# Two attention and expert layers on one core: the second bias leaves TensorE, GpSimd's weight splits come earlier, table reads move

### What is the reference?

```python
x = x + attention0(layernorm(x)) ;  t = layernorm(x)
for i in range(8):                                   # layer 0: 256 -> 1024 -> 256
    h = silu(t @ w1[i] + b1[i])
    out = out + (h @ w2[i] + b2[i]) * comb[:, i:i+1]
x = x + out
x = x + attention1(layernorm(x)) ;  t = layernorm(x)
for e in range(8):                                   # layer 1: 256 -> 2 x 672 -> 256
    a, g = split(t @ W1[e] + b1[e])
    out = out + comb[:, e:e+1] * ((a * silu(g)) @ W2[e] + b2[e])
x = x + out
```

### Which lines change?

- The selector matmul, its bf16 bias parts and the steps that made them are gone. In layer 1 the bias is a 113th row under the second weights' first K tile, loaded by DMA and split with the weights; the activation operand has a row of ones (high) and zeros (low) there. In layer 0 the bias is loaded beside the first bias, VectorE multiplies it by the block's gates ahead of time, and the operation that empties the bank adds it.
- GpSimd makes all constants at its start, no longer adds the projection bias (VectorE does, after the softmax), and splits the 12 pieces as they are cast. ScalarE casts them earlier: the last two before the second normalisation instead of between and after its parts; in layer 1 the first two before the first normalisation.
- SyncE no longer waits for each load of the first three experts; ScalarE waits on a semaphore for each part instead. The third expert's load no longer waits for the attention product.
- In layer 0, ScalarE reads its tables between the two activations instead of after them, and VectorE reads them ahead of xT_lo instead of behind it.

```diff
@@ sync: load_expert @@
-                    sp.dma_start(to, src).then_inc(raw_dma[half], 16)
-                    loads[half] += 1
+                    bias = f.bias_row and part == 2
+                    if e < SLOTS:
+                        sp.dma_start(to, src).then_inc(part_in[part], 16)
+                        if bias:
+                            sp.dma_start(w2[f.kh:, 0, :], ffn_w[L][5][e:e + 1, :]).then_inc(part_in[part], 16)
...
-                    if e < SLOTS:
-
-                        sp.wait_ge(raw_dma[half], 16 * loads[half])
-                        there = end // (WORDS[L] // PIECES)
-                        for _ in range(there - handed[0]):
-                            sp.sem_inc(lay[L].first_in, 1)
...
                 for e in range(SLOTS):
-                    if e == SLOTS - 1:
-                        sp.wait_ge(s.av_mm, 8)
-                        if L == 0:
-                            sp.wait_ge(const_done, 2)
-                        load_biases(L)
                     if (L, e) != (1, 0):
                         load_expert(L, e, 0)
@@ gpsimd @@
-                pool.wait_ge(s.conv_in, 48)
-                wait_xn(pool, s, TILES)
-                for g in range(3):
-                    tiles = slice(4 * g, 4 * g + 4)
-                    pool.tensor_tensor(xres[:, tiles, :], xres[:, tiles, :],
-                                       bproj[:, :].unsqueeze(1).to_broadcast([P, 4, C]), ALU.add).then_inc(s.b_added, 1)
@@ scalar: first_high and its places @@
-                        act.wait_ge(s.first_in, q + 1)
+                        there = (1 + (f.bias_row and q % PIECES == 2)) * (q // PIECES + 1)
+                        act.wait_ge(part_in[q % PIECES], 16 * (SLOTS * L + there))
...
+                if L == 1:
+                    act.wait_ge(lay[0].moe_done, 1)
+                    first_high(0, 2)
...
-                first_high(0, 1)
+                if L == 0:
+                    first_high(0, 1)
                 values_out(0)
-                first_high(1, 2)
+                if L == 0:
+                    first_high(1, 2)
                 values_out(1)
                 first_high(2, 3)
                 values_out(2)
+                first_high(3, 4)
                 exponentials(0)
                 exponentials(1)
                 values_out(3)
-                first_high(3, 4)
+                first_high(4, 5)
...
                 attn_out(1)
+                first_high(5, 6)
                 values_out(6)
...
                 values_out(7)
-                first_high(PIECES, PIECES + 2)
+                first_high(6, 8)
                 for j in range(0, 8, 2):
...
                     if j < 4:
-                        first_high(PIECES + 2 + j // 2, PIECES + 3 + j // 2)
+                        first_high(8 + j // 2, 9 + j // 2)
...
+                first_high(10, 12)
                 nc.scalar.activation(table_out[0:BN, 2 * L:2 * L + 1], row_sum[:, 0:1], ACT.Sqrt)
-                first_high(2 * PIECES, 2 * PIECES + 1)
                 deviations(s.var2, 0, s.std2)
-                first_high(2 * PIECES + 1, 2 * PIECES + 2)
                 deviations(s.var2, 1, s.std2)
-                first_high(2 * PIECES + 2, 2 * PIECES + 3)
...
-                first_high(2 * PIECES + 3, 3 * PIECES)
@@ scalar: step @@
                     for j in range(2):
+                        if L == 0 and j == 1:
+                            e_next = expert_of(b + 1)
+                            pieces = piece_range(act, b)
                         act.wait_ge(s.h_mm, f.chunks * b + j + 1)
...
-                    e_next = expert_of(b + 1)
-                    pieces = piece_range(act, b)
+                    if L == 1:
+                        e_next = expert_of(b + 1)
+                        pieces = piece_range(act, b)
@@ vector @@
+                for g in range(3):
+                    tiles = slice(4 * g, 4 * g + 4)
+                    nc.vector.tensor_tensor(xres[:, tiles, :], xres[:, tiles, :],
+                                            bproj[:, :].unsqueeze(1).to_broadcast([P, 4, C]), ALU.add).then_inc(s.b_added, 1)
...
+                def gate_bias(b):
+                    e = dve.value_load(col(tab_e, b), min_val=0, max_val=E - 1)
+                    dve.wait_ge(seed_in, e + (E * L + 1))
+                    if after(b, 1):
+                        dve.wait_ge(s.e_sb, b)
+                    nc.vector.tensor_scalar(gated_bias[:, :], seed_row(L, e % SLOTS)[:, f.wide:f.wide + C],
+                                            col(gate_tab, b), None, ALU.mult).then_inc(s.gated, 1)
+                    dve.wait_ge(s.gated, b + 1)
...
+                def tables(b, last):
+                    pieces = None if last else piece_range(dve, b)
+                    if after(b, 1) and not f.bias_row:
+                        gate_bias(b - 1)
+                    return pieces
...
+                    if L == 0:
+                        pieces = tables(b, last)
...
                     if not last:
                         xT_low(b + 1)
-                        pieces = piece_range(dve, b)
+                    if L == 1:
+                        pieces = tables(b, last)
...
+                        else:
+                            nc.vector.scalar_tensor_tensor(out=y_sb(b - 1), in0=bank[6][:, 0:C],
+                                                           scalar=col(gate_tab, b - 1), in1=gated_bias[:, :],
+                                                           op0=ALU.mult, op1=ALU.add).then_inc(s.e_sb, 1)
@@ tensor: second_product @@
-                    pe.matmul(bank[6][:, 0:C], expert_sel[:, e, :], bias_rows[:, :],
-                              start=True, stop=False)
...
-                        mm = product(bank[6][:, 0:C], hT_hi[0:f.kh, k, :], hT_lo[0:f.kh, k, :], high[:, k, :],
-                                     low[:, k, :], False, k == f.kt - 1)
+                        rows = f.kh + (f.bias_row if k == 0 else 0)
+                        mm = product(bank[6][:, 0:C], hT_hi[0:rows, k, :], hT_lo[0:rows, k, :], high[0:rows, k, :],
+                                     low[0:rows, k, :], k == 0, k == f.kt - 1)
```

More of the change, by code:

```diff
@@ L56, in __init__ @@
         self.wide, self.kt, self.kh, self.chunk, self.chunks = wide, kt, kh, chunk, wide // chunk
+        self.bias_row = int(kh < P)
+        self.seed_wide = wide + (0 if self.bias_row else C)
 FFN = [Ffn(wide=1024, kt=8, kh=128, chunk=512), Ffn(wide=1344, kt=6, kh=112, chunk=336)]
@@ L61 @@
 SLOT_WORDS = max(WORDS)
-SEED_WIDE = max(f.wide for f in FFN)
+SEED_WIDE = max(f.seed_wide for f in FFN)
 LN_EPS = (1e-6, 1e-5)
@@ L73, in __init__ @@
         self.conv_in = sem(f"conv_in_{L}")
-        self.bias_in = sem(f"bias_in_{L}")
         self.route_in = sem(f"route_in_{L}")
@@ L116, in __init__ @@
         self.seeded = sem(f"seeded_{L}")
-        self.bias_cast = sem(f"bias_cast_{L}")
-        self.bias_sub = sem(f"bias_sub_{L}")
         self.store = sem(f"store_{L}")
@@ L132, in __init__ @@
         self.e_mm = sem(f"e_mm_{L}")
+        self.bias_hot = sem(f"bias_hot_{L}")
+        self.gated = sem(f"gated_{L}")
         self.e_sb = sem(f"e_sb_{L}")
@@ L136, in __init__ @@
         self.raw_ready = sem(f"raw_ready_{L}")
-        self.first_in = sem(f"first_in_{L}")
         self.first_hi = sem(f"first_hi_{L}")
@@ L164, in metaformer @@
         xres = sb("xres", [P, TILES, C])
-        region_d = sb("region_d", [P, SEED_WIDE + C])
+        region_d = sb("region_d", [P, max(HEADS * BN, SLOTS * SEED_WIDE - TILES * C)])
         with nc.sbuf_tensor("region_a", [P, 4096], F32) as region_a:
@@ L186, in metaformer @@
         bproj = sb("bproj", [P, C])
-        bias_rows = sb("bias_rows", [96, C], BF16)
-        expert_sel = sb("expert_sel", [96, E, P], BF16)
+        gated_bias = sb("gated_bias", [P, C])
+        bias_rows = sb("bias_rows", [P, 2, P])
         wroute = sb("wroute", [P, KC, E])
@@ L200, in metaformer @@
         attnT = region_d[0:BN, 0:HEADS * BN].rearrange("p (h n) -> p h n", h=HEADS)
-        bias_raw = region_d[0:96, SEED_WIDE:SEED_WIDE + C]
         kT = sb("kT", [P, KC, BN])
@@ L288, in metaformer @@
         seed_in = sem("seed_in")
+        part_in = [sem(f"part_in{i}") for i in range(PIECES)]
         raw_dma = [sem(f"raw_dma{i}") for i in range(2)]
@@ L371, in expert_views @@
             w1 = w[:, slot, 0:KC * f.wide].rearrange("p (k n) -> p k n", k=KC)
-            w2 = w[0:f.kh, slot, KC * f.wide:KC * f.wide + f.kt * C].rearrange("p (k n) -> p k n", k=f.kt)
+            w2 = w[0:f.kh + f.bias_row, slot, KC * f.wide:KC * f.wide + f.kt * C].rearrange("p (k n) -> p k n", k=f.kt)
             return w1, w2
         def seed_row(L, slot):
-            return seed_rows[:, 0:SLOTS * FFN[L].wide].rearrange("p (s n) -> p s n", s=SLOTS)[:, slot, :]
+            wide = FFN[L].seed_wide
+            return seed_rows[:, 0:SLOTS * wide].rearrange("p (s n) -> p s n", s=SLOTS)[:, slot, :]
         @block.sync
```

(97 more changed lines are left out.)

### What does the profiler show before the change?

One profiled execution on the slowest core, in us unless ns is written; L12 is line 12 of the kernel. 1 busy time (PEld: TensorE's weight loads), 2 busy tenths in 40 slices (PEclk: granted clock), 3 DMA queues, 4 the chain that ended last, 5 costly groups with the idle time before them and its releaser, 6 DMA issues.

```text
span 641.3 us, 15713 instructions
## 1 busy us (share of the span) xinstructions
PE 573.6 (89%) x3702; PEld 497.8 (78%) x3703; DVE 325.8 (51%) x721; ACT 330.0 (51%) x586; POOL 297.4 (46%) x361
## 2 busy tenths in 40 slices
PE   7998956999999999998869977679999999999972
PEld 3887724888888888887539865269999999999972
DVE  6637584254442445543165377833556556646320
ACT  5683403565655566555146834034565666666430
POOL 3786213355445454544217643134446565554432
PEclk9999678999999999999879997789999999999985
DMA  6424774145532452135132157551254645322120
GB/s 225 146 67 143 252 238 148 33 127 116 154 74 33 124 114 65 33 71 135 35 98 86 46 164 248 173 154 27 39 159 88 200 119 134 74 69 41 28 34 9
DMA packets 43625, 69.35 MB, mean 108 GB/s; under 512 B 5280, under 2 KB 35024, under 8 KB 43600
## 3 DMA queue, kind: packets, MB, share of 16 engines
q1 hardware_dynamic: 32656, 54.86, 26.8%
q0 software_dynamic: 10944, 14.17, 12.6%
HBM read 56.43 MB, written 13.63 MB: 109 GB/s over the span
## 4 chain that ended last, share of the span: by engine, by line
PE 73%; DVE 10%; DMA 5%; issue 4%; ACT 2%; POOL 2%; DVEq 1%; ACTq 0%; POOLq 0%; SPq 0%
PE banks L1133 16%; PE banks L1135 15%; PE banks L1134 15%; PE banks L1341 6%; PE banks L1164 5%; PE banks L1310 2%; PE banks L1141 2%; PE banks L1225 2%; DMA expert_io<-xn_dram,gcol 2%; PE banks L1259 2%; DVE stats L838 2%; DVE onehot_row L1021 2%; DMA xres<-in_x_dram 1%; PE banks L1248 1%; DVE raw L857 1%
## 5 line engine op out<-in xcount | busy, mean ns | idle before, releaser
L1133 PE MATMUL banks<-w_hi,xT_hi 128*128 x336 | 120.9, 360 | 3.2 <-DVE xT_lo L1061 2.6
L1133 PE MATMUL banks<-w_hi,hT_hi 128*128 (+1 forms) x392 | 117.8, 301 | 6.4 <-DVE hT_lo L1103 5.9
L1135 PE MATMUL banks<-w_hi,xT_lo 128*128 x336 | 115.8, 345 | 0.0
L1134 PE MATMUL banks<-w_lo,xT_hi 128*128 x336 | 115.1, 343 | 0.0
L1134 PE MATMUL banks<-w_lo,hT_hi 128*128 (+1 forms) x392 | 112.7, 288 | 0.0
L1135 PE MATMUL banks<-w_hi,hT_lo 128*128 (+1 forms) x392 | 112.7, 287 | 0.0
L1133 PEld LDWEIGHTS banks<-w_hi,hT_hi 128*128 128x128 f32 (+1 forms) x392 | 76.7, 196 | 11.9 <-issue 11.2
L776 ACT COPY banks<-seed_rows 128x1024 f32 (+1 forms) x58 | 66.7, 1151 | 30.7 <-issue 13.5
L594 POOL DMA_INDIRECT expert_io<-xn_dram,gcol x58 | 58.7, 1011 | 47.6 <-POOL gcol L590 43.6
L567 POOL TENSOR_TENSOR w_lo<-raw,w_hi 128x1024 fp32r<-128x1024 f32 (+1 forms) x24 | 57.2, 2400 | 50.7 <-ACT w_hi L649 50.5
L1134 PEld LDWEIGHTS banks<-w_lo,hT_hi 128*128 128x128 f32 (+1 forms) x392 | 76.9, 196 | 0.0
(11 more groups left out here) (189 smaller groups left out, 991.7 us busy)
## 6 DMA issues: line engine op xcount, KB each, us to landing
raw<-in_L_ffn_w_dram SPq DMA_DIRECT2D x32, 512.0 KB
raw<-in_L_ffn_W_dram SPq DMA_DIRECT2D x16, 672.0 KB
raw<-in_L_ffn_W_dram SPq DMA_DIRECT2D x16, 336.0 KB
seed_rows<-in_L_ffn_b_dram SPq DMA_DIRECT2D x8, 672.0 KB
seed_rows<-in_L_ffn_b_dram SPq DMA_DIRECT2D x8, 512.0 KB
xn_dram<-raw SPq DMA_DIRECT2D x6, 512.0 KB, 3.0
xres<-in_x_dram SPq DMA_DIRECT2D x3, 512.0 KB, 4.5
wqkv<-in_L_conv_W_qkv_dram SPq DMA_DIRECT2D x2, 768.0 KB, 5.9
```

The costliest lines, as they stand in the source:

```text
L1133: pe.matmul(out, hi, w_high, start=first, stop=False, skip_group_check=onto)
L1134: pe.matmul(out, hi, w_low, start=False, stop=False, skip_group_check=onto)
L1135: return pe.matmul(out, lo, w_high, start=False, stop=last, skip_group_check=onto)
```

### How fast was the old version?

| | before |
|---|---|
| median of 3 runs | 640.38 us (639.81 to 643.04) |
| profiled execution: its time, its span | 643.09 us, 641.3 us |
| TensorE matmul busy | 573.6 us (89%) |
| VectorE, ScalarE, GpSimd busy | 325.8, 330.0, 297.4 us |
| attention and routing, layer 0 / layer 1 | about 0 to 110 us / 320 to 428 us |
| expert blocks, layer 0 / layer 1 | about 110 to 316 us / 428 to 634 us |
| DMA of 512 KB (xn_dram from raw), issue to landing | 3.0 us |

### Faster or slower?

New time over old: 0.974, so faster.

The changed kernel takes 622.95 us (median of 4 runs, 619.71 to 628.76) against 640.1 us before (636.89 to 643.04): a ratio of 0.974, 95% interval 0.969 to 0.979. Measured once more beside 13 runs of before it took 620.58 us, a ratio of 0.967 (0.964 to 0.971). The profiled execution took 628.76 us, with a span of 627.0 us.

A forecast was written before the change was run, and what follows sets the result against it. The prediction took TensorE to set the pace in both expert stages. Its terms, -5.5 (bias matmul), -4 (table reads), -6 (second normalisation) and +2.5 (third expert's waits), summed to -13 us: about 627 us, range 619 to 635.

The forecast's parts named there:

- The bias matmul: Both expert stages: dropping the bias matmul in every second product, about 0.1 us a block over 56 blocks, gives back 5.5 us.
- The table reads: Layer 0's blocks: reads moved ahead start xT_hi, the split and hT_lo about a microsecond earlier; 4 of 6.5 us back.
- that gating off the chain: Layer 0's blocks: the bias, gated ahead by VectorE, was claimed to be off the chain; no cost counted.
- The second normalisation: Both layers: splits ahead save 2 us in the first group, and the 1.03 us cast leaves the chain; 6 us in all.
- Layer 1's attention: ScalarE waits between attention outputs for the third expert's second piece, behind a GpSimd split and a DMA; 2.5 us lost.
- The way to a slower kernel that the prediction named: Third-expert waits of some 10 us in both layers, layer 0 blocks 0.2 us late: about 645 us; slower, chance 0.04.

### Why the prediction of 627 us was nearly right, and which of its terms were not

The change made the kernel 2.6% faster (640.1 to 622.95 us; 3.3% in a second measurement). TensorE, which sets the pace, does 56 matmuls less (6.2 us by a run that put them back), and its operands reach it earlier in layer 0's blocks and in its second normalisation; part of that was given back in layer 1's attention. The forecast was 13 us, the measured gain 17 us, and it came so close in part by luck, as two wrong terms cancelled.

**The bias matmul: 5.5 us forecast, 6.2 us shown.** The prediction took 0.1 us a block from its share of the chain. Undisturbed steps went from 6.84 to 6.72 us in layer 0 and from 6.85 to 6.74 us in layer 1. With one such matmul put back in every block the kernel took 626.8 instead of 620.6 us. The bias row added under layer 1's second weights shows no cost: the steps of layer 1 shortened as much.

**The table reads: 4 us forecast, 5.9 us left over in the traces, by another path than was read.** Layer 0's blocks lost 8.9 us in the profiled execution, of which 26 shorter matmul streams make 3.0; every second step had taken 7.1 to 7.5 us, and nearly all now take 6.72. The prediction said that the steps with a weight split are the long ones, because VectorE then comes late to hT_lo, the low part of the hidden values. The trace of before does not bear that out: steps without a split took 7.26 and 7.11 us, and quick steps of 6.83 us had one. From the third step to the 23rd the long ones are those in which xT_lo, the low part of the next block's input, starts 0.3 to 0.6 us ahead of the step's transposes; in the quick ones it starts 0.9 to 1.3 us ahead, and in the changed kernel 1.3 us or more in nearly every step. The remedy was right all the same, since the moved reads bring xT_hi and xT_lo forward, in the long steps by about the microsecond that was forecast. That the late xT_lo is what holds TensorE is read from the trace; no run shows it by itself, and none prices the reads without the gating of the bias.

The prediction also called that gating off the chain. It is so only where it stands, with the reads, ahead of xT_lo: with the reads and the gating behind xT_lo the kernel took 647.4 us, 26.9 us more, and VectorE emptied the bank only after 2.2 us of reads and the gating, then split, then came to hT_lo, up to 1.7 us too late for TensorE. In the kernel before the reads stood there too, without the gating, and layer 0's blocks took 186.6 us instead of these 202.5: in that order the gated bias cost more than the matmul that it replaced.

**The second normalisation: 3 us a layer forecast, 8.0 and 2.4 us in the profiled executions (6.0 and 4.3 us in the second).** The mechanism was right, the sum left out the clock. VectorE's groups fell from 3.41 to 1.38 us with GpSimd quiet, and a 2.38 us GpSimd subtraction alone, added to the changed kernel, brought the 3.41 us back. The Trainium skill, on its page "SBUF — State Buffer", section "Who interferes with whom", says that GpSimd and a VectorE tensor_scalar in a two-port mode take turns at one port pair, the second one fully blocked. By that rule the trace agrees: the subtraction of 2.38 us added 2.03 us to a group; that the operation runs in such a mode no run here shows.

The prediction stopped there. Before the change TensorE then idled 3.6 us, its granted clock fell to 0.50, the lower of its two levels, 1.2 GHz, and the routing products ran at half pace; after it, the wait was 0.7 us and the clock stayed at 1.00 until the routing. The Trainium skill's "TensorE: Matmul & The Clock Gate", section "Part 1: The HAM clock gate", names recent activity of TensorE as what sets the level. This trace agrees as far as the 3.6 us of idling go; in the second execution of the changed kernel the clock fell at about 69 us behind a wait of 0.7 us alone.

Putting two casts back cost 4.8 us and made the stage 21.6 us long, GpSimd's work alone made it 22.3 instead of 17.1 us; the kernel before had 25.1. So some 5 of the 8 us are shown to be the splits (3 against the execution of the changed kernel whose clock fell early and whose stage took 19.1 us). Of the rest, 1.5 us lie in the last 16 routing matmuls, which took 3.42 us before and 1.90 us after, because in that execution of before the clock fell a second time, at 76 us; no run settles why.

**Layer 1's attention: a loss of 2.5 us forecast, 4.6 to 9.1 us measured.** This term was mis-sized for the same reason. The place was named: ScalarE waits for the third expert's load between two attention copies. It waited 3.3 and 1.0 us, TensorE ran out of work for 1.9 us, and its clock fell to half, in one execution until the projection, in the other until about 358 us. With five of layer 1's earlier casts moved up one place, so that the load was released sooner, one wait of 2.0 us was left, the clock stayed at 1.00 and the stretch took 47.8 us, as before the change.

The sum by stages goes by the profiled executions, whose spans are 14.3 and 19.9 us below the one of before; the median of 17 us lies between them. The normalisations gave 10.4 and 10.3 us where 6 were forecast, the blocks 12.5 and 12.8 where 9.5 were, and the attention took 9.1 and 4.6 where 2.5 was; the other stretches gave 0.5 and 1.5 us. The way to a slower kernel that the prediction named, waits for the third expert in both layers and a late VectorE in every block, was real in kind: layer 1 had the wait, and the reads and the gating put back brought the late VectorE.

### What carries over to other kernels?

Price a wait of the pacing engine twice: by its length, and by the clock at which the engine may come back; here waits of TensorE of 1.9 and 3.6 us went with losses of 5 to 9 us in their stretches, though not every wait was followed by a low clock. Work moved off the critical engine lands in another engine's queue: look at what stands ahead of it there, register reads included, before calling it free. Before tying long steps to an operation, look for steps that have it and are quick. When a helper engine works earlier, ask which transfers it releases and who, in order, will stand waiting for them.

### What did the runs show of the hardware?

- With the table reads and the gating put back, three steps of one loop had TensorE waiting 1.60, 1.67 and 1.59 us. After the first two its matmuls took 0.41 to 0.42 us instead of 0.28 us for most of the next product and the steps took 10.35 and 10.27 us; after the third the clock stayed at 1.00 and the step took 8.87 us. I had counted only the wait.
- The same kernel ran layer 1's attention in 56.9 and 52.4 us in two executions: the low clock set in between 350 and 354 us in both and ended several microseconds apart, a spread that no edit made.
- Three register reads and the waits around them took 2.21 us of VectorE's issue time, more than four times the 0.48 us operation that empties the bank behind them.
